# Filler products on TensorE ahead of each turned bank of exponents, and six instead of two behind the head products

### Which function is being tuned?

```python
# x: (16, 512, 128), adj: (16, 512, 512)
h = relu(layernorm(x)); x = x + L0(h, adj)
h = relu(layernorm(x)); x = x + L1(h, adj)
h = relu(layernorm(x)); x = x + L2(h, adj)
h = relu(layernorm(x)); x = x + L3(h, adj)

def L0(h, adj, W, a):
    Wh = einsum('bnf,of->bno', h, W)
    e = leaky_relu((Wh @ a1)[:, :, None] + (Wh @ a2)[:, None, :], 0.2)
    att = softmax(where(adj == 0, -inf, e))
    return einsum('bij,bjo->bio', where(adj == 0, 0, att), Wh)

def L1(h, adj, W, b, a):                       # 4 heads of 32
    v = (h @ W.T + b).reshape(B, N, 4, 32)
    logits = leaky_relu(l_src[:, :, None, :] + l_dst[:, None, :, :], 0.2)
    probs = softmax(where(adj == 1, logits, -9e15), axis=2)
    return einsum('bijh,bjhc->bihc', probs, v)
```

### Which lines change?

Six fillers instead of two run behind the head products. Ahead of each turn of a unit's exponents, one filler goes into the bank that the turn will write, after the wait for the bank and before the wait for the exponents. For the second unit of layer 0 there is a new wait, for the copy of the first spread out of that bank.

```diff
-KEEP_WARM = {"heads": 2, "norm1": 8, "turned1": 4, "norm2": 6, "turned2": 3}
+KEEP_WARM = {"heads": 6, "norm1": 8, "turned1": 4, "norm2": 6, "turned2": 3, "unit": 1}
...
                     pe.wait_ge(p.dst_copied, HEADS)
                 elif unit >= 2:
                     pe.wait_ge(p.pT_copied, unit - 1)
+                elif unit == 1:
+                    pe.wait_ge(p.dst_copied, 1)
+                keep_warm("unit", p.banks[unit % 2])
                 pe.wait_ge(p.probs_ready, unit + 1)
                 for j in range(C):
                     last = t.transpose(p.banks[unit % 2][:, j * P:(j + 1) * P],
```

### What does the profiler show before the change?

How to read it: one execution, slowest core, us unless ns; L and a number is a source line. 1 busy time by engine, 2 the same in 40 slices (tenths; PEclk the granted TensorE clock), 3 DMA queues, 4 the chain that set the end, 5 groups by cost and what they waited for, 6 DMA issues and landing times.

```text
span 169.0 us, 2806 instructions; the slowest of 8 cores (165.5 to 169.0 us)
## 1 busy us (share of the span) xinstructions
PE 141.9 (84%) x960; PEld 101.0 (60%) x960; DVE 135.1 (80%) x410; ACT 109.4 (65%) x228; POOL 33.1 (20%) x45
## 2 busy tenths in 40 slices
PE   6958989699997763677777799796999999999992
PEld 2434759686744342555555554382888778888871
DVE  0078896998799999999999967978977686686681
ACT  3001259996569696999999994827527666575630
POOL 2043100029820000000000540713050233031100
PEclk9995589999999999999999999999999999999999
DMA  4999910000000000000000000000000000000004
GB/s 78 238 304 315 316 72 4 0 0 0 6 0 0 2 0 0 0 4 0 0 4 0 8 0 0 4 2 0 0 4 0 0 0 0 0 4 0 0 0 124
DMA packets 4622, 6.28 MB, mean 37 GB/s; under 512 B 256, under 2 KB 2304, under 8 KB 4608
## 3 DMA queue, kind: packets, MB, share of 16 engines
q1 hardware_dynamic: 4464, 5.84, 11.4%
q10 hardware_dynamic: 144, 0.27, 1.0%
HBM read 5.58 MB, written 0.52 MB: 36 GB/s over the span
## 4 chain that ended last, share of the span: by engine, by line
PE 47%; DVE 35%; DMA 5%; ACT 4%; POOL 3%; issue 3%; DVEq 0%
DVE probs L623 11%; DVE probs L633 11%; PE bank L1049 5%; PE bank L1052 5%; PE bank L1050 5%; DMA xin<-in_x 5%; PE bank L1076 3%; PE bank L1035 3%; PE bank L950 3%; PE bank L1079 3%; PE bank L886 3%; POOL rstd L355 3%; PE bank L938 2%; PE bank L916 2%; DVE stats L593 2%
## 5 line engine op out<-in xcount | busy, mean ns | idle before, releaser
L938 PE MATMUL bank<-ident,probs 128*128 128x128 f32 x160 | 24.2, 278 | 11.8 <-ACT probs L413 11.7
L633 DVE SCALAR_TENSOR_TENSOR probs<-spread,s_lift,probs 128x512 f32<-128x512 f32 x40 | 30.0, 761 | 0.0
L413 ACT ACTIVATE probs<-probs,shift 128x512 f32<-128x512 f32 x40 | 28.8, 719 | 1.6 <-DVE shift L652 1.4
L355 POOL TENSOR_TENSOR rstd<-var_eps,power 128x4 f32<-128x4 f32 x8 | 11.4, 1419 | 90.7 <-DVE var_eps L607 90.7
L623 DVE CUSTOM_DVE_ANT_0 probs<-spread,mask 128x512 f32<-128x512 f32 x40 | 27.3, 699 | 1.2 <-ACT spread L405 1.2
L938 PEld LDWEIGHTS bank<-ident,probs 128*128 128x128 f32 x160 | 17.4, 141 | 17.4 <-issue 9.8
L422 ACT ACTIVATE pT<-bank 128x512 f32<-128x512 f32 x40 | 23.3, 592 | 1.0 <-PE bank L938 0.9
L399 ACT ACTIVATE hT<-bank 128x512 f32<-128x512 f32 x8 | 4.7, 591 | 14.2 <-PE bank L916 14.2
L928 PE MATMUL bank<-hT,dst_rep 128*128 128x512 f32 x20 | 11.0, 664 | 0.7 <-ACT hT L399 0.7
L593 DVE BATCH_NORM_STATS2 stats<-xin 128x6 f32<-128x128 f32 x16 | 4.2, 292 | 9.1 <-DMA xin<-in_x 9.0
L886 PE MATMUL bank<-ones_h 128*128 128x512 bf16 x44 | 11.4, 390 | 0.0
(11 more groups left out here) (160 smaller groups left out, 327.0 us busy)
## 6 DMA issues: line engine op xcount, KB each, us to landing
adj_i<-in_adj SPq DMA_DIRECT2D x8, 256.0 KB, 9.5
adjt_i<-in_adj_t SPq DMA_DIRECT2D x2, 1024.0 KB, 12.9
weights_sb<-in_weights SPq DMA_DIRECT2D x1, 579.0 KB, 11.4
xin<-in_x SPq DMA_DIRECT2D x2, 256.0 KB, 10.0
out<-pT SPq DMA_DIRECT2D x2, 256.0 KB, 2.3
weights_sb<-in_weights ACTq DMA_DIRECT2D x1, 261.0 KB, 4.5
```

The costliest lines, as they stand in the source:

```text
L355: g.tensor_tensor(p.rstd[:], p.var_eps[:], power[:], op=ALU.pow).then_inc(p.rstd_ready, 1)
L413: s.activation(row, row, ACT.Exp, bias=p.shift[:, head, c:c + 1], accum_out=p.den[:, head, c:c + 1]).then_inc(p.probs_ready, 1)
L633: v.scalar_tensor_tensor(row, p.spread[:, max(head - 1, 0), :], p.s1_lift[:, head, c:c + 1], row, ALU.min, ALU.subtract, reverse1=True).th ...
L938: last = t.transpose(p.banks[unit % 2][:, j * P:(j + 1) * P], p.probs[:, unit // 4 % 2, unit % 4, j * P:(j + 1) * P], ident[:])
```

### How fast was the old version?

| | before |
|---|---|
| measured, median of 3 | 171.66 us |
| the profiled execution | 171.22 us |
| span of its slowest core (core 0) | 169.0 us |
| spans of the 8 cores | 165.5 to 169.0 us |
| mean granted TensorE clock of the cores | 0.949 to 0.979 |
| core 0: TensorE busy | 141.9 us (84%) |
| core 0: VectorE busy | 135.1 us (80%) |
| core 0: ScalarE busy | 109.4 us (65%) |

### Did it help?

New time over old: 1.0075, so slower.

| | before | after |
|---|---|---|
| measured, median of 17 runs each | 171.87 us (170.19 to 173.62) | 172.81 us (171.92 to 173.79) |
| ratio, 95% interval | | 1.0075 (1.0048 to 1.0102) |
| slowest core's span, profiled execution | 169.0 us | 171.3 us |
| fastest core's span, profiled execution | 165.5 us | 167.5 us |
| mean granted clock of the cores | 0.949 to 0.979 | 0.98 to 0.99 |

A forecast was written before the change was run, and what follows sets the result against it. It took the chain behind the head products and layer 0's turns as bounding: 0.8 + 0.7 = 1.5 us, of which 1.1 us counted: 171.66 + 1.1 = 172.8 us, range 170.7 to 174.7 us.

The forecast's parts named there:

- The four more fillers behind the head products: Behind the head products, in the chain that ends last: four more fillers cost about 0.8 us.
- Eight layer-0 turns: Layer 0, eight banks turned with TensorE in the chain: 1.73 us at most, over half hidden, 0.7 us left.
- Fillers in layer 1 cost nothing: Layer 1 turns: VectorE busy for all of 60 to 70 us, so a filler costs nothing and better clock gains nothing.
- The deduction from 1.5 to 1.1 us: Whole kernel: slowest core changes and cores differ in what they pay, so 1.1 us of the 1.5 us sum counts.
- The strongest way to the other side: Products of 15 to 23 us run in half the time at 2.4 GHz: 170 us; chance of over 0.5% faster 0.19.

The follow-up runs named there:

- the seven last fillers alone: Kernel before plus only fillers ahead of the second graph's four layer-0 and last three layer-1 units, two behind the head products: ratio 1.0023 to before.
- the other 33 and not these: Changed kernel without fillers ahead of the second graph's four layer-0 and last three layer-1 units, six behind the head products kept: ratio 1.0019 to before.

### Why the prediction came out right in time and wrong in two of its terms

**The main cause.** The change makes the kernel slower because the single fillers ahead of the turns lengthen the ends of layers 0 and 1: 0.97 us from the first graph's layer-1 norm to the second's (8.31 to 9.28 us) and 0.61 us from the first graph's layer-2 norm to the second's (10.54 to 11.15 us), on cores at full clock and between the starts of GpSimd's inverse roots of the variances. With all 40 of them and only two fillers behind the head products the kernel took 172.61 us, beside 171.66 us before, with the same 9.28 and 11.15 us, ratio 1.0055 (1.0020 to 1.0089); with six behind the head products and none ahead of the turns it took 171.06 us, with 8.33 and 10.55 us.

**The time.** 172.8 us was predicted and 172.81 us measured, 1.0075 of before (1.0048 to 1.0102). The agreement to 0.01 us is luck: one term was too large and one was missing.

**The four more fillers behind the head products, taken at 0.8 us.** This step failed. They cost nothing that can be measured: 171.06 us with them alone, ratio 0.9967 (0.9932 to 1.0002). The prediction read a piece of 0.87 us in the chain that ended last on one core, and took every added piece there to move the end. Before, the two fillers behind the head products are in that chain on core 0 alone, at 1.2 GHz; after, the six are in the chain of none of the eight cores. On the slowest core after, the chain up to 19.3 us is a transfer of the adjacency, and on cores at full clock the time from the second graph's layer-0 norm to the first graph's layer-1 norm is 19.22 us before and 19.23 us after.

**Eight layer-0 turns at 0.216 us each, 1.73 us at most, rather over half hidden, 0.7 us left.** The mechanism was right and the size a little low: 0.97 us. Half of it is in TensorE's own chain, two fillers in a row of products (0.43 us). The other half comes by way of ScalarE: its copies of the first graph's banks wait for a filler, and it reaches the second graph's exponents 0.52 us late. With only the first graph's four fillers of layer 0 (and nine in layer 1) the stretch was 8.85 us; with only the second graph's four of layer 0 (and its last three of layer 1) it was 8.84 us. So each group of four costs about 0.54 us alone, a little more than half of the 0.97 us that they cost together. The price of one filler held: eight in a row took 1.73 us, 0.216 us each, before and after. The Trainium skill, "TensorE: Matmul & The Clock Gate", section "Wait — 56ns, not 53.3ns?", gives 215.7 ns from start to start for 512 columns at 2.4 GHz and 426.7 ns at 1.2 GHz; the trace agrees, with 0.216 us, and 0.435 us at the lower level.

**Fillers in layer 1 cost nothing, since VectorE is busy throughout and TensorE waits 0.29 us before a turn.** This step failed too, at the end of the layer. It is right for 49 us. From the second graph's layer-1 norm to the first graph's layer-2 norm it is 49.44 us before and 49.46 us after, with 29 fillers in it. But ScalarE leaves that stretch later than before, and behind it TensorE is in the chain: the end of layer 1 took 0.61 us more. The 0.29 us is a mean over 40 banks and hid the turns with no wait ahead of them. With the seven last fillers alone the end took 0.19 us more, with the other 33 and not these 0.42 us. The 0.19 us is TensorE's, here on core 1 before:

```profile
96.18 1.04 PE L938 MATMUL bank<-ident,probs 128*128 128x128 f32 x8
97.21 1.10 PE L1009 MATMUL bank<-pT,hT 128*128 128x512 f32 x2
```

and after:

```profile
99.08 0.38 PE L886 MATMUL bank<-ones_h 128*128 128x512 bf16 x1
99.29 0.60 PE L941 MATMUL bank<-ident,probs 128*128 128x128 f32 x4
99.73 0.38 PE L886 MATMUL bank<-ones_h 128*128 128x512 bf16 x1
99.94 0.60 PE L941 MATMUL bank<-ident,probs 128*128 128x128 f32 x4
100.38 1.02 PE L1012 MATMUL bank<-pT,hT 128*128 128x512 f32 x2
```

Two banks that were turned one behind the other now have a filler ahead of each, with nothing to wait for: 1.03 us from the first turn to the product before, 1.30 us from the first filler to it after. With the seven last fillers alone 0.19 us of this is left behind that product.

The 0.42 us is ScalarE's. These are its exponents of the second graph and, behind them, its half of the first graph's normed rows, on core 1 before:

```profile
93.16 0.71 ACT L413 ACTIVATE probs<-probs,shift 128x512 f32<-128x512 f32 x1
94.00 0.88 ACT L429 ACTIVATE hn<-xin,lift,rstd 128x128 f32<-128x128 f32 x2
```

and after:

```profile
96.20 0.71 ACT L413 ACTIVATE probs<-probs,shift 128x512 f32<-128x512 f32 x1
96.91 0.87 ACT L429 ACTIVATE hn<-xin,lift,rstd 128x128 f32<-128x128 f32 x2
```

GpSimd's inverse root for that norm starts at 91.34 us before and 93.82 us after, so the rows start 2.66 us behind it before and 3.09 us after. The exponents start 1.82 us behind it before and 2.38 us after. On cores where they start at 1.67 us ScalarE waits 0.18 us for GpSimd, and the rows start at 2.66 us all the same. In the traces of all eight kernels a start up to 1.96 us is free and what exceeds it is paid, here 0.42 us. So fillers that cost nothing within layer 1 still make ScalarE late for its end: its copies of the turned banks wait for them. No run moves ScalarE's work by itself.

**The deduction from 1.5 to 1.1 us, since the slowest core changes.** The price is 1.6 us on a core at full clock, and the measured rise in time about 1.3 us (0.75% of 171.87). What gives back the difference is probably the clock. Among 30 executions of the kernel before, set beside four of the experiments, 31 of 240 cores had a mean clock of 0.962 or less, and one of these was the slowest core 13 times; among 17 executions after there was none. Without those 31, the slowest core's span before would average 169.01 instead of 169.43 us. With six fillers behind the head products alone the mean span of the eight cores fell by 0.33 us (standard error 0.15 us) and the mean clock rose from 0.971 to 0.976, which points the same way. That is an argument from the spans, and no run isolates it.

**The strongest way to the other side: the clock stays at 2.4 GHz up to 24 us and the kernel gains 2 us.** The clock did what this rival asked, up to 22 us, and the time did not follow. In the profiled executions no core after fell below full clock ahead of 22 us, where three of eight had before. But six of eight then had a low stretch between 22 and 31 us, where before three had. Busy time of core 0 after (the window and its length, PE, PEld, DVE, ACT and POOL busy, the granted clock, DMA share, GB/s):

```profile
21.00:23.00 2.00, 0.69 (x6) 0.38 (x5) 2.00 (x6) 0.55 (x1) 0.00 (x0) 0.98 0.33 122
23.00:25.00 2.00, 1.68 (x8) 1.69 (x9) 1.86 (x9) 1.98 (x7) 0.00 (x0) 0.50 0.15 55
```

TensorE is busy for only 0.69 us of the 2 us before the clock falls. It waits there for the first exponents of layer 0, which the single filler ahead of that wait doesn't bridge.

### What carries over to other kernels?

A filler ahead of a wait is free only while the engine really waits at that place; where turns, products and copies follow one another, it costs up to its full length (0.216 us here), and a second engine can pass the lateness on to a later place. Look at the ends of stages, where the engine that covered for the others runs out of work: the fillers there cost most. Leaving them out is no gain by itself: with only the 20 fillers within layer 1 the time was 1.0008 of before (0.9962 to 1.0054). A higher mean clock is no gain by itself: ask in which stretch it rose, and which engine that stretch waits for. Compare stages between fixed events on one core rather than whole times, as the last three of the four stages here repeat to 0.02 us on the full-clock cores of a kernel, where the times scatter by over 1 us.

### What was not expected of the hardware?

- A low clock has very different prices. In the traces before and after, between 22 and 30 us, it makes the stretch from the second graph's layer-0 norm to the first graph's layer-1 norm 20.0 to 20.7 us instead of 19.22, and the next one 0.3 to 0.4 us longer; on the slowest core after, whose low stretch ended last, at about 30 us, the next one is 1.04 us longer (10.32 instead of 9.28 us). Between 57 and 75 us it costs nothing: 49.44 us on a core at full clock and 49.43 us on one at 0.50 for most of 60 to 72 us.
- A second fall, right behind the first, is the dear one. With fillers only in the inner units of layer 1, core 4 had the first from 22 to 30 us and a second within 34 to 40 us (busy time of that core; the column behind POOL's is the granted clock):

```profile
34.00:40.00 6.00, 4.89 (x27) 4.48 (x28) 4.43 (x18) 5.44 (x14) 3.91 (x6) 0.74 0.00 0
```

  The stretch between the two layer-1 norms was then 11.52 us, where five cores with the first fall alone had 8.74 or 8.75 us, and the core was the slowest of its execution, at 171.2 us. Of these 2.8 us the second fall itself took 1.6 us: two groups of layer-0 products and the turn behind each took 4.53 us instead of 2.90 us. The other 1.1 us was there when the second fall began. With six fillers behind the head products alone two cores had such a pair of falls, at 11.45 and 11.44 us.
- The kernel before scatters more than the one after, 170.19 to 173.62 us against 171.92 to 173.79 us, though its cores at full clock are faster.
